# Row gathers and their sums spread batch by batch, one-hot operands exchanged, some evictions moved ahead of the exponentials, in a four-layer network on one core

**Trace summary.** The page is one execution under the profiler, slowest core; times in us unless marked ns, Lnnn a source line. Parts: engine busy times, 40 slices in busy tenths (PEclk is TensorE's granted clock), DMA queues, the critical chain, the costliest instruction groups (busy, mean ns, idle before and its releaser), DMA issues. The chain is left out here.

```text
span 2690.0 us, 41947 instructions
## 1 busy us (share of the span) xinstructions
PE 2071.5 (77%) x15212; PEld 1541.8 (57%) x15212; DVE 1529.4 (57%) x3814; ACT 1025.1 (38%) x1945; POOL 1110.7 (41%) x967
## 2 busy tenths in 40 slices
PE   5886799599999867700794887788478788869997
PEld 3665698466667635300682555566356565647775
DVE  6995422465665473477344775411467599945553
ACT  3775244144444430133341444133134355533332
POOL 3442463433442216586786753352465200012221
PEclk9996699699999986955896678699699799979998
DMA  3001377200000035965771000222231000010000
GB/s 101 2 2 36 107 234 208 86 10 9 13 11 3 19 134 184 367 211 181 238 215 50 21 12 11 104 88 70 88 109 45 1 2 2 2 37 1 0 0 32
DMA packets 122014, 204.57 MB, mean 76 GB/s; under 512 B 19416, under 2 KB 66433, under 8 KB 118027
## 3 DMA queue, kind: packets, MB, share of 16 engines
q1 hardware_dynamic: 97966, 139.93, 15.5%
q0 software_dynamic: 23872, 62.29, 8.2%
HBM read 137.34 MB, written 64.82 MB: 75 GB/s over the span
## 5 line engine op out<-in xcount | busy, mean ns | idle before, releaser
L2915 PE MATMUL banks<-ident,L1o_hid 128*128 128x128 f32 x288 | 41.2, 287 | 166.1 <-DMA L1o_hid<-mixed,L1f_token_of 156.1
L316 POOL TENSOR_TENSOR L1x_soft<-L1x_soft,L1x_rinv 128x616 f32<-128x616 f32 x64 | 77.8, 1216 | 211.1 <-DVE L1x_rinv L247 210.9
L1758 PEld LDWEIGHTS banks<-L3f_w,L3f_hT 128*128 128x128 f32 x1024 | 127.2, 196 | 30.7 <-issue 29.9
L2915 PEld LDWEIGHTS banks<-ident,L1o_hid 128*128 128x128 f32 x288 | 33.1, 146 | 172.9 <-DMA L1o_hid<-mixed,L1f_token_of 157.3
L1749 PE MATMUL banks<-L3f_xT,L3f_w 128*128 128x512 f32 x256 | 129.8, 638 | 0.0
L1758 PE MATMUL banks<-L3f_w,L3f_hT 128*128 128x128 f32 x1024 | 127.8, 279 | 0.0
L1769 ACT ACTIVATE L3f_hT<-banks,L3f_b 128x512 f32<-128x512 f32 x128 | 87.2, 686 | 105.1 <-PE banks L1749 102.2
L1780 DVE SCALAR_TENSOR_TENSOR L3f_acc<-banks,L3f_gates,L3f_acc 128x128 f32<-128x128 f32 x256 | 72.0, 344 | 96.8 <-PE banks L1758 96.1
L703 POOL TENSOR_TENSOR L0x_soft<-L0x_soft,L0x_rinv 128x1232 f32<-128x1232 f32 x32 | 71.9, 2247 | 98.4 <-DVE L0x_rinv L638 98.4
L2242 POOL DMA_INDIRECT L0e_rows<-xn_rows,L0f_token_of x78 | 77.9, 999 | 62.6 <-PE banks L2582 34.9
L2548 ACT ACTIVATE L0e_hT<-banks,L0e_w 128x256 f32<-128x256 f32 x156 | 69.0, 473 | 87.2 <-PE banks L2591 87.2
(11 more groups left out here) (541 smaller groups left out, 6039.0 us busy)
## 6 DMA issues: line engine op xcount, KB each, us to landing
hidden<-L1h_hid SPq DMA_DIRECT2D x24, 768.0 KB, 7.7
L0e_w<-in_L0f_w SPq DMA_DIRECT2D x39, 320.0 KB, 3.4
L0e_w<-in_L0f_w SPq DMA_DIRECT2D x39, 258.0 KB, 3.1
mixed<-L1m_out SPq DMA_DIRECT2D x32, 256.0 KB, 2.1
L3x_keys<-L_keys SPq DMA_DIRECT2D x6, 1232.0 KB
xn_rows<-L1f_xn_all SPq DMA_DIRECT2D x3, 2048.0 KB
L1h_w<-in_L1f_w SPq DMA_DIRECT2D x24, 256.0 KB, 6.5
L1h_b<-in_L1f_b SPq DMA_DIRECT2D x24, 256.0 KB, 8.1
```

What stands on the lines that cost most here:

```text
L316: pool.tensor_tensor(tile, tile, rinv[n % 2][:, :].unsqueeze(2).to_broadcast([P, U, NK]), ALU.mult).then_inc(probs_ready, 1)
L1758: last = pe.matmul(y_bank[e % 2][:, b * P:(b + 1) * P], hT[e % 2][:, c, b * P:(b + 1) * P], w2[:, e, c, :], start=(c == 0), stop=(c == FC ...
L2915: last = pe.transpose(turn_bank[k % 4][:, c * P:(c + 1) * P], hid[e % N][:, q, c * P:(c + 1) * P], net.ident[:, :])
```

**Old kernel.**

| what | value |
|---|---|
| median time (3 runs) | 2689.61 us (2679.33 to 2693.31) |
| profiled execution: its time, its span | 2691.84 us, 2690.0 us |
| busy share of TensorE, VectorE, ScalarE, GpSimd | 77%, 57%, 38%, 41% |
| L1x, 500 to 880 us: TensorE, VectorE busy; granted clock | 355.49 us, 234.97 us; 0.94 |
| L3x, 1945 to 2105 us: TensorE, VectorE, GpSimd busy; clock | 132.68, 104.96, 86.33 us; 0.96 |
| VectorE's wait for the last product into `token_of`, L0f, L1f, L2f | 12.9, 12.1, 13.6 us |
| VectorE's wait for the counts' products, L0f, L1f, L2f | 6.3, 14.6, 8.7 us |
| TensorE's transposes in L3x waiting for GpSimd's division | 21.3 us in 16 waits |
| ScalarE idle before the exponentials of L1f, L2f | 19.7, 8.3 us |

**Task.**

```python
def xattn(x, context, Wq, Wk, Wv, Wo, bo):        # L1: 16 heads, L3: 8 heads, of 64; context 32 x 77 x 96
    q, k, v = heads(x @ Wq), heads(context @ Wk), heads(context @ Wv)
    attn = softmax(einsum('bhsd,bhld->bhsl', q, k) * 64 ** -0.5)
    return merge(einsum('bhsl,bhld->bhsd', attn, v)) @ Wo + bo

# the mixtures: each token goes to its top two experts (L0: 8, L1: 24 with a capacity, L2: 8)
topv, topi = top_k(logits, 2); gate = softmax(topv)
out = sum(gate[:, k] * expert[topi[:, k]](x) for k in range(2))

x = x + L0_xattn(ln(x), ctx);  x = x + L0_ffn(ln(x))     # routing L0f
x = x + L1_xattn(ln(x), ctx);  x = x + L1_ffn(ln(x))     # routing L1f
x = x + L2_xattn(ctx, ln(x));  x = x + L2_ffn(ln(x))     # routing L2f
x = x + L3_xattn(ln(x), ctx);  x = x + L3_ffn(ln(x))
```

**Patch.** Three parts. In the wide attentions, the rows of a batch have a buffer and a semaphore of their own (8 batches deep, where there were two turns), GpSimd gathers one batch at every batch, and VectorE adds one batch's rows at every batch in two places of the unit; variances and normalization come one batch later, in turns with kept keys the transposes of the normalized rows do too, and the second turn's kept keys are fetched after the first scores. In the routings, `high` becomes the stationary operand and `low` the moving one, and the product, now with tiles down the partitions, is copied to SBUF, transposed and copied out. Of the first piece beside a routing, 3 (L0f, L2f) or 12 (L1f) evictions are put ahead of the exponentials.

```diff
-            got = [[sb(f"got{i}{k}", [P, 4, P]) for k in range(2)] for i in range(2)]
+            got = [[sb(f"got{i}{k}", [P, P]) for k in range(2)] for i in range(8)]
...
-            if t + 1 < NTURN:
-                found = [(t + 1, j) for j in range(J * i // (3 * TU), J * (i + 1) // (3 * TU)) if j in jobs_of(t + 1)]
+            if t + 1 < NTURN and t + 1 < ready:
+                found = [(t + 1, heads)] if i == 9 * HU else []
+            elif t + 1 < NTURN:
+                found = [(t + 1, j) for j in range(J * i // (3 * TU), J * (i + 1) // (3 * TU))]
...
-        def combine(dve, t):
-            dve.wait_ge(gathered[t % 2], (t // 2 + 1) * 8 * 16)
-            for k in range(2):
-                for b in range(4):
-                    g = 4 * t + b
-                    last = dve.scalar_tensor_tensor(x[:, g, :], got[t % 2][k][:, b, :], pre["routed"].gate[:, k, g:g + 1],
-                                                    x[:, g, :], ALU.mult, ALU.add)
-                last.then_inc(combined if k else mixed, 1)
-                dve.wait_ge(combined if k else mixed, t + 1)
+        def combine(dve, g, k):
+
+            if k == 0:
+                dve.wait_ge(gathered[g % 8], (g // 8 + 1) * 2 * 16)
+            else:
+                dve.wait_ge(mixed, g + 1)
+            dve.scalar_tensor_tensor(x[:, g, :], got[g % 8][k][:, :], pre["routed"].gate[:, k, g:g + 1],
+                                     x[:, g, :], ALU.mult, ALU.add).then_inc(combined if k else mixed, 1)
+
+        def combined_at(n):
+
+            m = n // HU
+            if n % HU or not pre:
+                return []
+            return [g for g in ([4, 5, 6] if m == 0 else [m + 6]) if g < NBATCH]
...
-            for t in range(min(2, ready)):
-                fetch(t)
+            if ready:
+                fetch(0)
...
+            if ready > 1:
+                sp.wait_ge(scores_ready, 1)
+            for t in range(1, ready):
                 fetch(t)
...
-                if pre and i % HU == 0 and i < 2 * HU and t + 2 < NTURN:
-                    gather(pool, t + 2, [2 * i // HU, 2 * i // HU + 1])
+                if pre and n % HU == 0:
+                    for g in ([8, 9] if n == 0 else [n // HU + 9]):
+                        if g < NBATCH:
+                            gather(pool, g)
...
-                combine(dve, 0)
+                for k in range(2):
+                    for g in range(4):
+                        combine(dve, g, k)
+                dve.wait_ge(combined, 4)
...
-                if i == HU and t + 1 < NTURN:
+                if i == VAR + HU and t + 1 < NTURN:
                     normalize(dve, t + 1)
+                for g in combined_at(n):
+                    combine(dve, g, 0)
                 if 1 <= n <= NU:
                     row_sums(dve, n - 1)
...
-                if pre and i == 0 and t + 1 < NTURN:
-                    combine(dve, t + 1)
-                if i == 0 and t + 1 < NTURN:
+                for g in combined_at(n):
+                    combine(dve, g, 1)
+                if i == VAR and t + 1 < NTURN:
+                    if pre:
+                        dve.wait_ge(combined, 4 * (t + 2))
                     dve.wait_ge(normed, t + 1)
                     variances(dve, t + 1)
...
             if ahead:
                 ahead.act_products(act)
+                ahead.act_piece(act, 0, range(lead))
             act.wait_ge(less_top, 1)
...
-                ahead.act_piece(act, k)
+                ahead.act_piece(act, k, range(lead if k == 0 else 0, 12))
...
             dve.wait_ge(tokens_ps, 1)
-            dve.tensor_copy(routed.token_of[:, :], token_bank[:, 0:H])
+            dve.tensor_copy(tokens[:, :], token_bank[0:H, 0:P]).then_inc(tokens_out, 1)
+            dve.wait_ge(turned, 1)
+            dve.tensor_copy(routed.token_of[:, :], turned_bank[:, 0:H])
...
-                    last = pe.matmul(token_bank[:, 0:H], low[:, b, r, :], high[:, b, r, :],
+                    last = pe.matmul(token_bank[0:H, 0:P], high[:, b, r, :], low[:, b, r, :],
                                      start=(b == 0 and r == 0), stop=(b == B - 1 and r == 1))
             last.then_inc(tokens_ps, 1)
+            pe.wait_ge(tokens_out, 1)
+            pe.transpose(turned_bank[:, 0:H], tokens[:, :], net.ident[0:H, 0:H]).then_inc(turned, 1)
```

More of the change, by code:

```diff
@@ L88, in wide_attention_stage @@
     NU, TU = NBATCH * HU, 4 * HU
+    VAR = HU if pre else 0
     with ExitStack() as ctx:
@@ L116, in wide_attention_stage @@
         if pre:
-            got = [[sb(f"got{i}{k}", [P, 4, P]) for k in range(2)] for i in range(2)]
-            gathered, mixed, combined = [sem(f"gathered{i}") for i in range(2)], sem("mixed"), sem("combined")
+            got = [[sb(f"got{i}{k}", [P, P]) for k in range(2)] for i in range(8)]
+            gathered, mixed, combined = [sem(f"gathered{i}") for i in range(8)], sem("mixed"), sem("combined")
         if post:
@@ L301, in invert_done, with gather @@
             pool.tensor_tensor(rstd2[:, :], rstd2[:, :], net.minus_half[:, 0:4], ALU.pow).then_inc(rstd2_ready, 1)
[L303 to L311, removed]
+        def gather(pool, g):
+            if g >= 8:
+                pool.wait_ge(combined, g - 7)
+            for k in range(2):
+                pool.indirect_dma_start(got[g % 8][k][:, :], None, pre["rows"][:, :],
+                                        bass.IndirectOffsetOnAxis(pre["routed"].read[:, g, k:k + 1], 0),
+                                        bounds_check=pre["n_rows"] - 1, oob_is_err=False).then_inc(gathered[g % 8], 16)
         def weigh(pool, n):
@@ L408, in fetch @@
                     sp.dma_start(vals[t % 2][:, :, 512 * u:512 * u + 512], kept["vals"][t, u, :, :, :]).then_inc(fetched[t % 2], 16)
-            for t in range(min(2, ready)):
-                fetch(t)
+            if ready:
+                fetch(0)
             if post and post["fill"]:
                 fill_zeros(net, None, sp)
-            for t in range(2, ready):
+            if ready > 1:
+                sp.wait_ge(scores_ready, 1)
+            for t in range(1, ready):
                 fetch(t)
@@ L419, in _ @@
             if pre:
-                gather(pool, 0, range(4))
-                gather(pool, 1, range(2))
+                for g in range(6):
+                    gather(pool, g)
             invert_root(pool, 0)
             if pre:
-                gather(pool, 1, range(2, 4))
+                gather(pool, 6)
+                gather(pool, 7)
             add_bias(pool, 0)
@@ L1986, in pe_piece, with act_piece @@
             last.then_inc(self.made, 1)
-    def act_piece(self, act, k):
-        if k >= 2:
+    def act_piece(self, act, k, jobs):
+        if k >= 2 and 0 in jobs:
             act.wait_ge(self.stored[k % 2], 32 * (k // 2))
-        for j in range(12):
+        for j in jobs:
             n = 12 * k + j
@@ L2009, in sp_end, with route @@
             sp.wait_ge(self.stored[i], 32 * len(self.pieces[i::2]))
-def route(nc, net, name, E, capacity, consts, routed, logits, beside=None, first=0):
+def route(nc, net, name, E, capacity, consts, routed, logits, beside=None, first=0, lead=0):
     grouped, wide = capacity is not None, routed.wide
@@ L2054, in route @@
             sem("found"), sem("high_ready"), sem("low_ready"), sem("tokens_ps"), sem("kept"))
-        token_bank = net.banks[4]
+        token_bank, turned_bank = net.banks[4], net.banks[5]
+        tokens = sb("tokens", [H, P]); tokens_out, turned = sem("tokens_out"), sem("turned")
         ahead = beside and KeysAhead(nc, net, ctx, f"{name}a", beside["w"], beside["heads"], beside["kept"],
@@ L2616, in chunked_moe_stage @@
     route(nc, net, "L2f", 8, None, dict(lower=net.t["lower"], whole=net.t["ones"], reset=net.t["reset8"],
-                                        base=net.t["base8"]), routed, logits, beside, 1)
+                                        base=net.t["base8"]), routed, logits, beside, 1, 3)
     chunk_experts(nc, net, net.t["L2f_w1"], net.t["L2f_w2"], routed, net.rows2)
@@ L3036, in build @@
                 route(nc, net, "L0f", 8, None, dict(lower=t["lower"], whole=t["ones"], reset=t["reset8"], base=t["base8"]),
-                      routed0, logits0, dict(w=w1, heads=16, kept=kept1, pieces=[(t, u) for t in range(READY_1) for u in range(2)]), 1)
+                      routed0, logits0, dict(w=w1, heads=16, kept=kept1, pieces=[(t, u) for t in range(READY_1) for u in range(2)]), 1, 3)
             gated_experts(nc, net, t["L0f_w1"], t["L0f_w2"], (t["L0f_g_col"], t["L0f_b_col"]), routed0, net.rows0)
@@ L3051, in build @@
                                                    base=t["base24"]), routed, logits,
-                      dict(w=w3, heads=8, kept=kept3, pieces=[(t, 0) for t in range(4)]), 2)
+                      dict(w=w3, heads=8, kept=kept3, pieces=[(t, 0) for t in range(4)]), 2, 12)
             routed2 = Routed(nc, part, "L2f", SLOTS_2 // P, routed.xn)
```

**Outcome.** The edit saved 2.4% of the run time.

The changed kernel takes 2625.12 us (median of 10, 2603.83 to 2635.84) against 2690.41 us (10 runs) before: ratio 0.9756, 95% interval 0.9726 to 0.9785, some 65 us less. The profiled executions have spans of 2615.8 and 2690.0 us. Marks that both traces have cut the 74.2 us between them into stages: the start of `left` (VectorE masks out each token's first expert, early in a routing), the write of `token_of`, and the first and last shift of an attention.

A forecast was written before the change was run, and what follows sets the result against it. Bounds: TensorE in the wide attentions, interrupted once a turn, and one dependent chain in the routings. Product 18, evictions 12, attentions 15 and heads 3 sum to 48 us, discounted to 44: 2646 us, range 2622 to 2680.

The forecast's parts named there:

- the attentions: Wide attentions L1x and L3x: splitting additions by batch shortens TensorE's waits for the shift; 15 us, plus 3 us from heads.
- The routing product: Three routings: exchanged operands end the product 7.5 us earlier, added steps cost 1.2 us; net 6 us each, 18 us.
- The step behind the forecast: Routing product: 128 streaming columns were expected to win TensorE's high clock; the last chunk's 32 records then take about 4.2 us.
- The evictions: Routings: evictions ahead of the exponentials cut L1f's wait for counts by about 8 us, L0f's and L2f's by 2 each; 12 us.
- the heads: Heads of the wide-attention stages: about 3 us gained.
- I take back 60%: L1x and L3x: splitting by batch recovers 60% of TensorE's 17.5 and 15.1 us waits for the shift, 20 us.
- closer packing: Wide attentions: some 5 us deducted from the 20 us because TensorE's work only packs closer.
- The strongest way to the other side: Clock stays 1.2 GHz, exchanged products cost 2 plus 1.2 us, three times; new order stalls TensorE longer: about 2705 us; slower 0.04.

**Why the prediction was right, and which term was too small.**

**The whole.** 2646 us was forecast, with 2622 to 2680 us as range; 2625 us came out. The kernel became faster in the places named, but the gain was 65 us and not 44, since one of three terms, the attentions, was taken at less than half; the time lies 3 us inside the fast end of the range. By the profiled pair, with 74 us between the spans, the routings gave 31.6 us (19.3 from the product, 12.3 from the evictions) and the two wide attentions 39.9 us. The main causes are TensorE's clock, which gave the product's 19.3 us and 11.6 us in L1x, and the shorter idle time of TensorE in L3x, 16.5 us. The forecast had the product's mechanism right; in the attentions it had the place right, and most of the gain came by ways that were not in its sum.

**The routing product: 18 us forecast, 19.3 us measured.** Before, in L2f, 128 records with 64 moving columns behind 128-column weight loads took 26.75 us at a granted clock of 0.50 (1.2 GHz) in all but the first microsecond, with TensorE busy throughout. After, 32 records take 3.68 us at 1.00, which is 115 ns a record against 209 ns. In cycles that is 276 against 251, so the exchange saves TensorE no work; the whole gain is the clock. A product that kept the 128-column load and only moved 128 columns instead of 64 to 78 had the clock at 1.00 as well and its table ready 4.5 us after the last one-hots, against 4.7 us in the changed kernel and 12.0 us before. So with the load left as it was, and more columns moved, the clock came. The step behind the forecast, which expected the high clock from 128 moving columns, was right. The last chunk's product ended 3.8 us after the chunk was ready (4.2 forecast), and the copy, the transpose and the hops added 0.7 us (1.2 forecast). The sum was closer than its parts: without the evictions ahead the three routings gave 6.4, 4.7 and 8.2 us, where 6 us each was forecast.

**The evictions: 12 us forecast, 12.3 us in one pair of traces, not resolved in time.** VectorE's waits for the counts in L0f, L1f and L2f fell from 6.3, 14.6 and 8.7 us to 4.3, 6.7 and 6.2 us. With the evictions put back they were 6.1, 15.6 and 7.8 us, and the routings 12.3 us longer. Of this, L1f's 8.9 us (8 forecast) are clear; the 1.8 and 1.6 us of L0f and L2f (2 each forecast) are not, since L0f alone took 49.3 to 52.8 us in five traces with the evictions ahead. That kernel's median, 2631.7 us, lies 64.5 us below the kernel before timed with it, the changed kernel's 65.3 us; so the timed runs, which scatter by 14 us and more, don't confirm that the end moves by it.

**The attentions: 18 us forecast (15 in the turns, 3 in the heads), 39.9 us measured (33.1 and 6.8).** Here the step that failed is "I take back 60%" of TensorE's waits for the shift, less 5 us for closer packing. The waits did fall, from 17.5 to 11.8 us in L1x and from 15.1 to 7.2 us in L3x, which is 13.6 us together. That is 42% of them and not 60%, and still the gain was more than twice the forecast, because two things were not in the sum. The heads, the stretches up to the first shift, gave 5.9 us in L3x, which five more traces repeat, and nothing clear of the scatter in L1x; whether the later fetch of the keys or the additions batch by batch gave the 5.9 us was not tried.

First, the clock. In L1x TensorE was nearly always busy, its idle time fell by 1.5 us only, and 11.6 of the 13.1 us are the same 2642 records done in less time, at a mean clock of 0.99 instead of 0.95. Before, VectorE's block of 8 additions and the variances, 3.75 us long, stopped TensorE for 2.08 us once a turn, and behind five of those six stops the clock stood at half for some microseconds; in the changed kernel the same six stops were 1.5 us long, and it fell behind none. With that block put back (the variances one batch earlier again, straight behind the additions), and the gathers left spread, L1x took 401.1 us (393.4 changed, 406.5 before), TensorE's wait was 16.7 us and the clock fell again, behind four of six stops of 1.96 us. From shift to shift, the five middle turns show what the fall costs: with the block a turn took 52.1 to 52.2 us where the clock stayed up and 53.7 to 55.4 us where it fell; in the changed kernel all five took 52.6 us. So in these turns the shorter stop gained nothing; the clock that no longer falls made the five 7.6 us shorter. The first and the seventh turn gave 5.4 us more, and the eighth nothing. With the additions in one burst but in two parts and a batch ahead of the variances, L1x kept its gain (389.2 us), and with the gathers in bursts too (391.8 us). So in L1x the block of additions and variances costs, and neither burst alone does; whether it is the block's length or the variances' earlier place was not separated.

Second, GpSimd in L3x. There a batch is one unit of 5.9 us, where in L1x it is two of 6.5 us, and before the change four gathers in a row, one every 1.3 us, held up the division for the next unit: in one case it began at 1985.69 us, right behind the fourth gather, 3.9 us after its operand was ready. TensorE's wait for the division fell from 21.3 to 8.3 us; the 21.3 us stood in the profile before and were left out of the sum. In L3x every part counts: with the additions in one burst it took 177.4 us, with the gathers in bursts 188.3 us, with the block of additions and variances 179.0 us, against 164.2 us with all of it spread and 184.2 us before. These losses add up to more than the gain, and the run with bursts of gathers also delayed the inverse root, which the old order did not. How much of L3x's 20 us belongs to the gathers alone, to the additions alone, or to the later fetch and transposes, stays open; shown is that two thirds of L3x's gain or more are lost when the burst of additions, the bursts of gathers or the block is put back alone.

**The strongest way to the other side.** The forecast's way to a slower kernel was an exchanged product that stays at 1.2 GHz, and a new order that stalls TensorE for longer. The first did not occur in any of the three routings (only in L0f did the first chunk begin at half); nor did the second, since TensorE's idle time fell by 1.5 us in L1x and by 16.5 us in L3x.

**What to carry to other kernels.**

Read the granted clock beside the busy share: an engine that is busy all the time at half clock has a gain to give that no wait shows. Exchanging the operands was worth 19 us here without saving a cycle. In L1x a stop of 2 us made a turn of 52 us 1.6 to 3.2 us longer where the clock fell behind it; where the clock stayed up, the turn was no longer than with shorter stops.

Work for the next turn on a side engine was better spread here, unit by unit; in the shorter units of L3x a burst of gathers, of additions, or of additions with variances each cost 13 to 24 us of 164.

When a forecast sums the waits of the bounding engine, all its releasers belong in the sum, not only the one that the change seems to be about; and a wait that shrinks is not yet time gained, as L1x shows, where waits 5.7 us shorter left the idle time nearly as it was.

**What the runs showed of the hardware that was not expected.**

**Busy and slow.** In L2f before, the product began at a granted clock of 1.00 after an idle time of 3.0 us; the clock fell (1.00 up to 1711.3 us, 0.50 from 1711.8 us) and stayed at 0.50 to the end, 26 us in which TensorE had records in flight without a gap. In a variant of the changed kernel with the same 128-column loads and 128 moving columns, also after 3.0 us idle, the L2f product began at 0.50, and the clock rose to 1.00 in the middle of it. In the changed kernel it held 1.00 through gaps of 1.36 us between chunks. The windows before, then those with 128-column loads and 128 moving columns:

```profile
1708.00:1713.00 5.00, 2.20 (x14) 2.23 (x15) 5.00 (x3) 0.41 (x1) 3.84 (x2) 0.87 0.73 292
1713.00:1718.00 5.00, 5.00 (x26) 5.00 (x25) 5.00 (x3) 0.00 (x0) 3.84 (x2) 0.50 0.25 90
```

```profile
1665.00:1668.00 3.00, 3.00 (x16) 3.00 (x16) 3.00 (x2) 0.00 (x0) 2.54 (x1) 0.50 0.36 134
1668.00:1670.00 2.00, 2.00 (x19) 2.00 (x19) 2.00 (x2) 0.00 (x0) 1.30 (x1) 0.93 0.03 8
```

The Trainium skill, "TensorE: Matmul & The Clock Gate", section "What's actually happening", says that the gate goes by how busy TensorE has been recently; in these rows TensorE's busy share is full at either clock, so it does not tell which clock is granted.

**An addition stretched by a division.** The 128x128 addition took 341 to 352 ns in L3x before. In the changed kernel one that starts together with GpSimd's division takes four times that, and ends just after it. From the timeline:

```profile
1924.62 1.21 POOL L324 TENSOR_TENSOR L3x_soft<-L3x_soft,L3x_rinv 128x616 f32<-128x616 f32 x1 [2.43 <-DVE L3x_rinv L257]
1924.62 1.36 DVE L211 SCALAR_TENSOR_TENSOR x<-L3x_got,L2f_gate,x 128x128 f32<-128x128 f32 x1
```

VectorE is busy 14 us longer in L3x (135.03 against 120.93 us), which is part of the price of spreading. The Trainium skill, "SBUF — State Buffer", section "SBUF: two separate sides", says that a VectorE instruction with two SBUF inputs and a GpSimd instruction that reads SBUF exclude each other for the whole instruction; the 1.36 us beside a division of 1.21 us agree. That the port is the cause was not tried here.
